# Attention's layer norm roots formed on VectorE instead of on ScalarE

## The edit

In the attention stage the reciprocal root is formed on VectorE: a first guess from the bits of the variance, and two Newton steps, the first with adjusted constants. `chunk_root` does the guess and the first step after the other work of unit 1, the second step and the shift after that of unit 2. ScalarE's square root goes from this stage, and the waits on it elsewhere are counted without these parts. The entry and the end run both steps together. The mixture's chunk norms stay as they were.

```diff
+                self.root_links = sem("norm_root_links")
+                self.root_parts = 0
...
-            v.wait_ge(nm.std_ready, part + 1)
+            v.wait_ge(nm.std_ready, part + 1 - nm.root_parts)
...
+        ROOTED = ('attn',)
+        ROOT_BITS, ROOT_A, ROOT_B = float(0x5F1FFFF9), 0.703952253, 2.38924456
+
+        def chunk_root(v, nm, parts, step):
+            at = lambda a: picked(a, parts)
+            base = 6 * nm.root_parts
+            def link(k, ins):
+                ins.then_inc(nm.root_links, 1)
+                v.wait_ge(nm.root_links, base + k)
+            y, var_ = at(rstd), at(var)
+            square = root_tmp[:, 0:TPC] if len(parts) == 1 else root_tmp[:].rearrange("p (c t) k -> p c t k", c=2)
+            if step == 0:
+                v.wait_ge(nm.var_ready, nm.vector_parts + 1)
+                link(1, nc.vector.tensor_scalar(y.bitcast(U32), var_.bitcast(U32), -0.5, ROOT_BITS, ALU.mult, ALU.add))
+                link(2, nc.vector.tensor_tensor(square, y, y, ALU.mult))
+                link(3, nc.vector.scalar_tensor_tensor(out=square, in0=square, scalar=-ROOT_A, in1=var_, op0=ALU.mult, op1=ALU.mult))
+                link(4, nc.vector.scalar_tensor_tensor(out=y, in0=square, scalar=ROOT_A * ROOT_B, in1=y, op0=ALU.add, op1=ALU.mult))
+            else:
+                part, nm.vector_parts = nm.vector_parts, nm.vector_parts + 1
+                nm.root_parts += 1
+                link(5, nc.vector.tensor_tensor(square, y, y, ALU.mult))
+                link(6, nc.vector.scalar_tensor_tensor(out=square, in0=square, scalar=-0.5, in1=var_, op0=ALU.mult, op1=ALU.mult))
+                nc.vector.scalar_tensor_tensor(out=y, in0=square, scalar=1.5, in1=y, op0=ALU.add, op1=ALU.mult).then_inc(nm.ready, 1)
+                v.wait_ge(nm.ready, 2 * part + 1)
+                nc.vector.scalar_tensor_tensor(out=at(shift), in0=at(shift), scalar=-0.5, in1=y, op0=ALU.mult, op1=ALU.mult).then_inc(nm.ready, 1)
+                v.wait_ge(nm.ready, 2 * part + 2)
+
+        def chunk_root_scalar(act, nm):
+            nm.scalar_parts += 1
...
                     if u == 1:
-                        chunk_norm_scalar(act, norm, norm_parts(n))
+                        chunk_root_scalar(act, norm)
...
-                    if u == 2:
-                        chunk_norm_end(v, norm, norm_parts(n))
+                    if u in (1, 2):
+                        chunk_root(v, norm, norm_parts(n), u - 1)
...
-            chunk_norm_end(v, norm, (CHUNKS - 1,))
+            for k in range(2):
+                chunk_root(v, norm, (CHUNKS - 1,), k)
...
-            chunk_norm_end(v, norm, (m,))
+            if plan[s][0] in ROOTED:
+                for k in range(2):
+                    chunk_root(v, norm, (m,), k)
+            else:
+                chunk_norm_end(v, norm, (m,))
```

More of the change, by code:

```diff
@@ L6 @@
+import math
 from contextlib import ExitStack
@@ L147, in build @@
         xn4 = sb("xn4", [P, TPC, D])
+        root_tmp = sb("root_tmp", [P, 2 * TPC, 1])
         xTs = sb("xTs", [P, CHUNK])
@@ L1033, in body @@
                 nc.scalar.activation(ex2[:], lg2[:], ACT.Exp).then_inc(q.gate_exp, 1)
-            chunk_norm_scalar(act, norm, (0,))
+            chunk_root_scalar(act, norm)
             for step in ("yL", 0, "keys"):
@@ L1039, in attn_scalar @@
                 body(n, n == 0, n == CHUNKS - 1)
-            chunk_norm_scalar(act, norm, (CHUNKS - 1,))
+            chunk_root_scalar(act, norm)
             route_copy(act, sparse_sems, CHUNKS, CHUNKS - 1, X1)
```

## The program it belongs to

```python
def _layernorm(x, axis=-1, eps=1e-05):
    m = jnp.mean(x, axis=axis, keepdims=True)
    v = jnp.var(x, axis=axis, keepdims=True)
    return (x - m) / jnp.sqrt(v + eps)
...
x = x + 0.5 * _L0_ffn_ref(_layernorm(x, axis=-1), ...)
x = x + _L0_attn_ref(_layernorm(x, axis=-1), ...)
x = x + 0.5 * _L0_ffn_ref(_layernorm(x, axis=-1), ...)
...
```

## Where the time went without the edit

| | before |
|---|---|
| median of 3 runs (lowest, highest) | 1907.32 us (1904.11, 1910.42) |
| profiled execution: its own time, its span | 1901.29 us, 1899.5 us |
| busy, share of the span: TensorE, VectorE, ScalarE, GpSimd | 66%, 66%, 38%, 44% |
| table loads at the square root of chunk norms (L246), whole kernel | 18, of 1283 ns |
| of TensorE, VectorE, ScalarE in the third body (371 to 425 us) | 50.87, 38.70, 23.64 us busy |

### Profiler output for the unedited kernel

One profiled execution on the slowest core, in us unless ns is written; L12 is line 12 of the kernel. 1 busy time (PEld: TensorE's weight loads), 2 busy tenths in 40 slices (PEclk: granted clock), 3 DMA queues, 4 the chain that ended last, 5 costly groups with the idle time before them and its releaser, 6 DMA issues. The chain is left out here.

```text
span 1899.5 us, 23602 instructions
## 1 busy us (share of the span) xinstructions
PE 1251.9 (66%) x6114; PEld 931.6 (49%) x6177; DVE 1259.0 (66%) x4089; ACT 720.0 (38%) x1409; POOL 843.2 (44%) x843
## 2 busy tenths in 40 slices
PE   3149769999999949946989989710001000799998
PEld 3138637677667637835767664400001000576766
DVE  6325466766776644536787767489999997466765
ACT  2137534444444416635655645400000000355554
POOL 2754580322221134547776540045555553255554
PEclk9999968999998969978899999855555555699999
DMA  9123210000000003310000005900001002000000
GB/s 329 50 64 106 83 37 3 23 19 18 16 19 11 12 22 95 101 50 23 16 17 13 1 1 121 167 0 1 1 1 45 1 1 45 0 6 12 6 11 12
DMA packets 85250, 73.98 MB, mean 39 GB/s; under 512 B 18111, under 2 KB 78915, under 8 KB 83588
## 3 DMA queue, kind: packets, MB, share of 16 engines
q1 hardware_dynamic: 76932, 55.80, 11.6%
q0 software_dynamic: 8192, 16.79, 3.0%
HBM read 37.43 MB, written 35.13 MB: 38 GB/s over the span
## 5 line engine op out<-in xcount | busy, mean ns | idle before, releaser
L346 POOL TENSOR_TENSOR s_h_low<-s_hf,s_h_high 128x512 fp32r<-128x512 f32 (+1 forms) x288 | 352.9, 1230 | 332.0 <-ACT s_h_high L342 331.2
L1860 POOL DMA_INDIRECT slots_in<-s_queries,s_to_slot x128 | 126.7, 990 | 370.7 <-DVE s_to_slot L1810 334.3
L342 ACT CAST s_h_high<-s_hf 128x512 fp32r<-128x512 f32 (+1 forms) x288 | 170.3, 591 | 42.7 <-DVE s_hf L489 23.2
L560 ACT ACTIVATE s_ga<-bank 128x512 f32<-128x512 f32 x192 | 115.0, 600 | 179.1 <-PE bank L622 178.8
L1013 ACT ACTIVATE s_scratch<-bank,s_negm 128x128 f32<-128x128 f32 (+1 forms) x320 | 108.4, 409 | 161.7 <-DVE s_negm L1099 161.0
L620 PE MATMUL bank<-s_x_high,s_m_high 128*128 128x512 f32 x384 | 162.5, 423 | 0.0
L621 PE MATMUL bank<-s_x_low,s_m_high 128*128 128x512 f32 x384 | 157.1, 409 | 0.0
L622 PE MATMUL bank<-s_x_high,s_m_low 128*128 128x512 f32 x384 | 156.5, 408 | 0.0
L1375 PE MATMUL bank<-s_wo,s_scratch 128*128 128x128 f32 x64 | 11.8, 369 | 206.4 <-DMA s_scratch<-by_channel_o 206.4
L890 PE MATMUL bank<-s_scratch 128*128 128x512 f32 x224 | 133.3, 680 | 0.9 <-ACT s_scratch L994 0.9
L1642 POOL TENSOR_TENSOR s_qS<-s_m_memory,s_scratch 128x2048 f32<-128x2048 f32 x16 | 64.9, 4056 | 151.4 <-DVE s_m_memory L1570 151.4
(11 more groups left out here) (285 smaller groups left out, 3450.9 us busy)
## 6 DMA issues: line engine op xcount, KB each, us to landing
s_qS<-slots_in SPq DMA_DIRECT2D x32, 256.0 KB, 3.1
slots_out<-s_ab_s SPq DMA_DIRECT2D x32, 256.0 KB, 2.4
slots_in<-s_hf SPq DMA_DIRECT2D x5, 1024.0 KB, 8.1
s_m_weights<-m_weights SPq DMA_DIRECT2D x3, 1024.0 KB, 15.1
s_m_weights<-m_weights SPq DMA_DIRECT2D x1, 2304.0 KB
s_x<-x SPq DMA_DIRECT2D x4, 512.0 KB, 6.2
slots_in<-s_queries,s_to_slot POOLq DMA_INDIRECT x128, 2.2
s_qS<-slots_in SPq DMA_DIRECT2D x16, 128.0 KB, 2.3
```

Source lines behind the costliest of these rows:

```text
L342: return copy(high, whole)
L346: return eng.tensor_tensor(low, whole, high.bitcast(F32), ALU.subtract)
L560: nc.scalar.activation(ga[:, j % 2, :], A[j % 2][:], mix.func).then_inc(q.ga_ready, 1)
L1860: nc.gpsimd.indirect_dma_start(slots_in, bass.IndirectOffsetOnAxis(to_slot[:, t, k:k + 1], 0), xn_ring[:, m, t % TPC, :], None).then_inc(q ...
```

## Timing with the edit

| | before | after |
|---|---|---|
| median of 20 runs each (lowest, highest) | 1902.97 us (1896.04, 1910.62) | 1909.39 us (1906.92, 1912.80) |
| span of the profiled execution | 1899.5 us | 1909.7 us |
| entry's normalizing to the last gate exponential of attention | 436.76 us | 447.34 us |
| its first body; bodies 2 to 8 | 70.03; 366.73 us | 74.02; 373.32 us |

What follows compares the result with a forecast made beforehand. In the attention stage TensorE was taken to set the pace, with room on ScalarE. 1.2 us for eight bodies, less 0.3 us at the entry, plus 1.0 us at the end made 1.9 us more: 1909.2 us, between 1902 and 1915 us.

Steps and rivals of the forecast that it cites:

- The table loads that leave are mostly hidden already: Attention bodies: the 2.8 us leaving ScalarE in each of eight bodies are mostly hidden, as TensorE is busy meanwhile.
- 0.15 us for each of eight bodies: Attention bodies: unit 3's maximum comes about 0.3 us late, TensorE's queue catches part; 0.15 us per body, 1.2 us in all.
- 0.3 us won at the entry, 1.0 us lost at the end: Attention's entry and end: seven VectorE operations, 1.5 us, replace wait and reciprocal; 0.3 us won at entry, 1.0 us lost at end.
- The strongest way to slower: Attention bodies: none of the added 1.3 us is caught, as when scores wait for the keys' copies; 1918 us.
- the 1.3 us: Each attention body: four VectorE operations before unit 2's maximum and two more before unit 3's, some 1.3 us in all.

## Review

### Why the prediction was right, and where its sum fell short

The measured change, 6.4 us slower (ratio 1.0034), lies inside the forecast range, which went from 5 us faster to 8 us slower. It falls into "slower by over 0.3%", which was given 0.17, and not into "within 0.3%", which was given 0.69; its interval (1.0024 to 1.0045) reaches into both. The sum was 1.9 us, less than a third of what came. That the forecast time of 1909.2 us meets the measured 1909.39 us is luck: it was added to a median of 1907.32 us from three runs, and the kernel before takes 1902.97 us over twenty, so a start 4.4 us too high made up for a change 4.5 us too small.

**The main cause.** VectorE's added operations stand in front of the row maxima of units 2 and 3 in bodies 2 to 8. With VectorE's root in units 1 and 2 these seven bodies took 373.32, 371.55, 372.29 and 373.24 us in four kernels (the change; with the first body undone; with the weights' splitting held back; with ScalarE's square roots and loads kept). With ScalarE's root in them they took 366.73, 367.32 and 367.13 us in three. With the same VectorE operations one unit later they took 366.13 us, and the kernel was back at 1.0010 of before (0.9993 to 1.0027). That is 5.8 us between the means of the first four and of the other four, and place, not number, makes it. These stretches come from one profiled execution of each kernel.

**"The table loads that leave are mostly hidden already": right.** With VectorE's root and the loads kept as well the bodies take 373.24 us, the same as without them (373.32 us). In the changed kernel the exponentials of unit 2 come 0.41 us earlier in the third body, but TensorE was busy with other products there, and nothing behind them came earlier. The Trainium skill's page "ScalarE: Activation LUTs", section "Table sets: the hidden batching unit", says that exponential and square root lie in different sets, so that changing between them needs two loads, and that exponential and tanh share one. The trace agrees: two loads of 1.28 us in each body before, and none at the tanh of the last chunk once the square root before it is gone.

**"0.15 us for each of eight bodies": the step that failed.** This term took the delay of the row maxima as its whole price, and took all eight bodies as alike; in bodies 2 to 8 it stands for 1.1 us, and they became 6.6 us longer. The delay itself was read nearly right. The five of these bodies that start at the same level of TensorE's clock in both kernels reach their last row maximum 0.41, 0.14, 0.28, 0.20 and 0.14 us later, 1.2 us together. The other two, which start at the high level before and at the low one (1.2 GHz) after, reach it 2.04 and 2.07 us later, and of that 1.84 and 1.90 us are there already at the maximum of unit 1, in front of which their body has no added operation. So 3.7 of the 6.6 us are two more starts at the low level, 1.5 us are the delay, and the last 1.3 us come at the ends of the bodies, behind the last maximum. The other kernels bear this out: worked out from the granted clock in half-microsecond stretches, TensorE spent about 78 to 83 us of bodies 2 to 8 at 1.2 GHz in the four kernels with the root in units 1 and 2, and 69 to 70 us in the other four. Why so small a delay goes with a clock that is low more often, these runs don't settle; they show that both went together when the operations were moved one unit.

**The first body was not like the others.** There GpSimd's splitting of weights runs beside units 0 to 2, and VectorE's small operations wait for it: three of the added ones last 1.08, 1.36 and 3.27 us instead of 0.16 us, and the maximum of unit 3 comes 3.6 us later. The kernel before already showed a 3.28 us shift at that place, and the prediction, which read the third body, didn't look. With the first body alone changed the kernel was 3.8 us slower (1.0 to 6.5 us). How much of the delay reaches the end of the body isn't settled: the first body took 74.02, 71.51 and 71.79 us in three kernels with these three operations caught alike, and 70.03 and 72.03 us in two with ScalarE's root in it. So its share stays wide, and the shares add up to more than the 6.4 us. The Trainium skill's page "SBUF — State Buffer", section "Who interferes with whom", says that VectorE and GpSimd share one pair of ports under an exclusive lock, and that a VectorE instruction with two SBUF inputs contends with a GpSimd instruction that reads SBUF. The trace agrees: the 3.27 us operation, with two SBUF inputs, ends 0.02 us after GpSimd's, and the maxima and copies from PSUM beside it keep their 0.67 to 0.69 us.

**"0.3 us won at the entry, 1.0 us lost at the end": right at those two places.** From the variance to the normalizing it went from 2.18 to 1.78 us at the entry and from 0.84 to 1.78 us at the end. What of the end's loss reaches the whole time isn't shown: the stretch from the last gate exponential to the end of the profile took 1214.32 us before and 1214.54 us after.

**The strongest way to slower** was put as eight bodies in which nothing of 1.3 us is caught, 1918 us. It went slower another way: most of the 1.3 us was caught, and the little that was left came together with more starts at TensorE's lower clock.

### What to carry to other kernels

Before work moves to another engine, look for what the waiting instruction behind the new place waits for: over seven bodies the same operations cost 6 us in front of the row maxima of units 2 and 3, and nothing one unit later. Read the odd iteration as well as the typical one; one 0.16 us operation that lasts 3 us beside another engine warns of what further ones will do there. Where TensorE's granted clock changes within a loop, as here, a delay of tenths of a microsecond on its path has to be given a wider range than its own length.

### What the hardware showed that was not expected

VectorE operations on 128x4 elements, 0.16 us alone, lasted up to 3.31 us beside GpSimd's 3.43 us subtraction of 128x1536 elements; not only operations with two inputs, but also the bit guess with one (1.08 us). Bodies with the same instructions came in two lengths, by whether TensorE's granted clock at their start was near 0.9 or near 0.5: 51.80 and 53.62 us in the kernel before, 52.36 and 54.24 us in the changed one.
